# An attention kernel whose exponentials are taken over three PSUM banks at a time

## The edit

Per pair, 12 of the 18 exponentials are issued as four instructions over three banks each, and each logarithm is issued as two halves (columns 0 to 2303 and 2304 to 4615), in the order: three bins of the first unit, half, three bins, half, three bins, half of the second logarithm, three bins of the second unit, half, and the last six bins one by one. A three-bank exponential waits for its third bin and releases its three banks together. TensorE's and VectorE's code stays the same.

```diff
@@ -45,6 +45,7 @@
 BANK = 512
 OFF = [t * (t + 1) // 2 * P for t in range(NT + 1)]
 FU = OFF[NT]
+HALF = FU // 2
 FB = FU + NT
 ZW = FB + NT // 2
 VW = D + 1
@@ -94,7 +95,6 @@
     return [(g + 1, 0), (g + 1, 1)] if h else [(g, 2), (g, 3)]
 
 
-EXPS = 6
 BIN_AFTER = (5, 7, 9)
 EPS_LN = 1e-5
 ONE_EPS = float(np.float32(1.0 + 1e-7))
@@ -401,9 +401,12 @@
                 nc.scalar.copy(wT[:, HB * n:HB * (n + 1), :].rearrange("p a d -> p (a d)"),
                                PS[:, n % 2, 0:HID]).then_inc(tr_copied, 1)
 
-            def log(g, u):
-                act.wait_ge(sum_ready, unit(g, u) + 1)
-                nc.scalar.activation(Z[:, u, 0:FB], Z[:, u, 0:FB], ACT.Ln).then_inc(log_ready, 1)
+            def log(g, u, half):
+                if half == 0:
+                    act.wait_ge(sum_ready, unit(g, u) + 1)
+                    nc.scalar.activation(Z[:, u, 0:HALF], Z[:, u, 0:HALF], ACT.Ln)
+                else:
+                    nc.scalar.activation(Z[:, u, HALF:FB], Z[:, u, HALF:FB], ACT.Ln).then_inc(log_ready, 1)
 
             def roots(g, u):
                 act.wait_ge(unit_in, unit(g, u) + 1)
@@ -420,6 +423,14 @@
                     nc.scalar.activation(PT[:, u % 2, k, :], PS[:, T0 + k % NTB, :], ACT.Exp,
                                          scale=-SIGMA).then_inc(p_ready, 1)
 
+
+            def three_exps(g, u, lo, first=False):
+
+                act.wait_ge(t_ready, unit(g, u) * NB + (lo + NTB))
+                if lo == 0 and not first:
+                    act.wait_ge(pv_done, unit(g, u) - 1)
+                nc.scalar.activation(PT[:, u % 2, lo:lo + NTB, :], PS[:, T0:T0 + NTB, :], ACT.Exp,
+                                     scale=-SIGMA).then_inc(p_ready, NTB)
 
             def copy_yT(b):
                 for n in range(2):
@@ -449,14 +460,15 @@
                 nc.scalar.preload_act_table_set("natural_log_exp_and_others")
                 if first:
                     act.wait_ge(stored[1], 16 * 2 * PARTS)
+                for half in range(2):
+                    if not begin:
+                        three_exps(*prev(g, h)[0], half * NTB, first=first)
+                    if not end:
+                        log(g, 2 * h, half)
                 if not begin:
-                    exps(*prev(g, h)[0], 0, EXPS, first=first)
+                    three_exps(*prev(g, h)[0], 2 * NTB, first=first)
                 if not end:
-                    log(g, 2 * h)
-                if not begin:
-                    exps(*prev(g, h)[0], EXPS, NB, first=first)
-                if not end:
-                    log(g, 2 * h + 1)
+                    log(g, 2 * h + 1, 0)
                 if end:
 
                     act.wait_ge(e_var, 1)
@@ -464,7 +476,11 @@
                     act.wait_ge(act_s, B + 1)
                     nc.scalar.activation(rstd[:, 0:NT], sd[:, 0:NT], ACT.Exp, scale=-0.5).then_inc(e_sd, 1)
                 if not begin:
-                    exps(*prev(g, h)[1], 0, NB, first=first)
+                    three_exps(*prev(g, h)[1], 0, first=first)
+                if not end:
+                    log(g, 2 * h + 1, 1)
+                if not begin:
+                    exps(*prev(g, h)[1], NTB, NB, first=first)
                 if end:
                     copy_xn2T(0)
             act_step(0, 0, begin=True)
```

## What the kernel has to compute

```python
neg_inner = einsum('bhie,bhje->bhij', tq, tk) - einsum('bhid,bhjd->bhij', sq, sk)
dist = arccosh(maximum(neg_inner, 1.0 + 1e-07))
scores = -dist ** 2 / sqrt(D)                       # D = 8
attn = softmax(where(causal, scores, -inf), axis=-1) * spike_mask
y = einsum('bhij,bhjd->bhid', attn, v)
x = x + (y @ W_out + b_out)
x = x + ffn(layernorm(x))
```

## Where the time went without the edit

| | |
|---|---|
| median of 3 runs | 750.26 us (748.8 to 761.98) |
| profiled execution | 747.52 us |
| its span | 745.7 us |
| TensorE busy | 596.5 us (80%), mean granted clock 0.851 |
| VectorE busy | 638.0 us (86%) |
| ScalarE busy | 625.3 us (84%) |
| exponentials of the bins, ScalarE | 288, 162.2 us busy, mean 602 ns, 28.3 us idle before them |
| logarithms, ScalarE | 32, 129.7 us busy, mean 4057 ns |

### Profiler output for the unedited kernel

How to read it: one execution, slowest core, us unless ns; L and a number is a source line. 1 busy time by engine, 2 the same in 40 slices (tenths; PEclk the granted TensorE clock), 3 DMA queues, 4 the chain that set the end, 5 groups by cost and what they waited for, 6 DMA issues and landing times.

```text
span 745.7 us, 10604 instructions
## 1 busy us (share of the span) xinstructions
PE 596.5 (80%) x3478; PEld 346.0 (46%) x3513; DVE 638.0 (86%) x1161; ACT 625.3 (84%) x482; POOL 110.6 (15%) x75
## 2 busy tenths in 40 slices
PE   2626555888897988898888798879888889869997
PEld 1312213545463636363545363626363636356574
DVE  5886999899989897999899969897999898975252
ACT  1223997999989999999999989998999999995441
POOL 3027005211111020202011202020202020221000
PEclk9856555989899989898979778978898979899999
DMA  4003431000000000000000000000000000000000
GB/s 117 0 0 42 100 97 45 15 15 15 15 15 15 15 15 15 14 14 14 14 14 14 14 11 18 8 20 0 28 5 23 0 1 0 1 1 1 1 29 28
DMA packets 13561, 15.08 MB, mean 20 GB/s; under 512 B 2400, under 2 KB 7904, under 8 KB 13536
## 3 DMA queue, kind: packets, MB, share of 16 engines
q1 hardware_dynamic: 12528, 14.23, 7.1%
q10 hardware_dynamic: 1008, 0.53, 0.3%
HBM read 9.50 MB, written 4.19 MB: 18 GB/s over the span
## 4 chain that ended last, share of the span: by engine, by line
PE 37%; ACT 24%; issue 19%; DVE 16%; another core or an unknown queue 2%; DMA 2%; SPq 1%; ACTq 0%; DVEq 0%
PE PS L860 13%; ACT X L410 9%; PE PS L868 6%; ACT Z L411 5%; DVE Z L619 5%; PE PS L843 5%; PE PS L884 4%; ACT PT L420 4%; DVE Z L632 3%; PE PS L895 2%; ACT Z L406 2%; PE PS L926 2%; PE PS L937 1%; PE PS L846 1%
## 5 line engine op out<-in xcount | busy, mean ns | idle before, releaser
L619 DVE TENSOR_SCALAR_CACHE_REDUCE Z<-PS 128x512 f32<-128x512 f32 (+3 forms) x384 | 192.6, 554 | 32.2 <-PE PS L843 16.8
L860 PE MATMUL PS<-ident,Z 128*128 128x128 f32 x1152 | 187.0, 288 | 37.3 <-ACT PT L420 35.5
L420 ACT ACTIVATE PT<-PS 128x512 f32<-128x512 f32 x288 | 162.2, 602 | 28.3 <-PE PS L868 14.8
L628 DVE TENSOR_TENSOR Z<-Z,X 128x4616 f32<-128x4616 f32 x32 | 178.6, 5588 | 0.0
L860 PEld LDWEIGHTS PS<-ident,Z 128*128 128x128 f32 x1152 | 145.6, 150 | 62.9 <-ACT PT L420 40.7
L632 DVE TENSOR_TENSOR Z<-Z 128x4616 f32<-128x4616 f32 x32 | 160.1, 5004 | 1.1 <-ACT Z L406 1.1
L843 PE MATMUL PS<-Ks,Qs 64*128 64x512 bf16 (+3 forms) x384 | 132.5, 385 | 29.9 <-DVE Z L619 23.1
L884 PE MATMUL PS<-PT,Vg 128*18 128x512 f32 (+7 forms) x768 | 126.3, 682 | 29.3 <-DVE yS L639 29.3
L410 ACT ACTIVATE X<-Z,mhalf 128x4616 f32<-128x4616 f32 x32 | 132.3, 4135 | 12.8 <-DVE Z L623 12.7
L311 POOL TENSOR_TENSOR Dg<-nident,Z 128x1024 bf16<-128x1024 f32 x32 | 65.3, 2042 | 500.6 <-DVE Z L632 500.6
L411 ACT ACTIVATE Z<-Z,phalf 128x4616 f32<-128x4616 f32 x32 | 132.1, 4129 | 0.0
(11 more groups left out here) (131 smaller groups left out, 348.6 us busy)
## 6 DMA issues: line engine op xcount, KB each, us to landing
Qs<-qk_parts SPq DMA_DIRECT2D x56, 48.0 KB
Ks<-qk_parts SPq DMA_DIRECT2D x56, 48.0 KB
qk_parts<-Z SPq DMA_DIRECT2D x6, 256.0 KB, 3.8
qk_parts<-PT SPq DMA_DIRECT2D x6, 256.0 KB, 3.2
xres<-in_L_attn_x SPq DMA_DIRECT2D x4, 256.0 KB, 5.5
out<-X SPq DMA_DIRECT2D x4, 256.0 KB, 2.3
Qs<-qk_parts SPq DMA_DIRECT2D x28, 32.0 KB
Ks<-qk_parts SPq DMA_DIRECT2D x28, 32.0 KB
```

The costliest lines, as they stand in the source:

```text
L420: nc.scalar.activation(PT[:, u % 2, k, :], PS[:, T0 + k % NTB, :], ACT.Exp, scale=-SIGMA).then_inc(p_ready, 1)
L619: nc.vector.tensor_scalar(Z[:, u, own:own + w], PS[:, Z0 + i % NZB, 0:w], ONE_EPS, None, ALU.max, ALU.min, accum_out=Z[:, u, col:col + 1]) ...
L628: nc.vector.tensor_tensor(Z[:, u, 0:FB], Z[:, u, 0:FB], X[:, u % 2, :], ALU.add).then_inc(sum_ready, 1)
L860: mm(PS[:, bank, o:o + P], Z[:, u, OFF[t] + jt * P:OFF[t] + (jt + 1) * P], ident[:], is_transpose=True, start=(o == 0), stop=True, skip_gr ...
```

## A guess before measuring

The prediction took ScalarE to set the pace, losing time only to TensorE's bank refills. Losses of 2.5 us or about 1 per pair made about +25 us over 14 to 15 pairs, cut to +22: 772 us, 755 to 788 (8 in 10).

## Timing with the edit

Change in run time: +8.1%.

The changed kernel takes 813.7 us (median of 4 runs, 803.96 to 815.65) against 752.0 us for the kernel before. The ratio is 1.081, with a 95% interval of 1.069 to 1.093: 8% slower. Its profiled execution took 811.85 us, with a span of 810.0 us and a mean granted TensorE clock of 0.842 (before: 0.851). A few executions of the kernel before came out over 1.5% above its fastest, and the ratios leave them out.

What follows compares the result with a forecast made beforehand.

Steps and rivals of the forecast that it cites:

- That ScalarE sets the pace and has no idle time before: ScalarE around the change: six exponentials, a logarithm, three, a logarithm, nine run without idle time, 18.1 us in the pair.
- That hiding the refills of the banks would save about 1.2 us of ScalarE's time per pair: ScalarE's 18 exponentials: with TensorE's bank refills hidden behind half logarithms, they cost about 1.2 us less per pair.
- That the sums, the scores and VectorE's clamps slide by 2.1 us: TensorE's first-unit bins end at 6.75 us instead of 4.63; sums, scores and clamps behind them slide by 2.1 us.
- That pairs without VectorE's normalisation (every second one) lose about 1 us and the others 2.5: Net per pair: 20.6 us of ScalarE, 2.5 worse; without normalisation about 1, clamps there starting an estimated 1.4 us earlier.
- That some of the loss falls into waits already there, so 22 instead of 25 us: Whole kernel: 14 to 15 pairs lose about 25 us, existing waits absorb some, leaving +22 us.
- That the clamps might not slide and 732 us come out: Strongest opposite case: clamps stay, waits vanish, 15 pairs save 1.2 us each, 732 us; faster by over 2% had chance 0.10.

## Afterwards

### Why the prediction was wrong

The forecast was slower by some 3%, 772 us with 755 to 788; measured were 813.7 us, slower by 8%.

In a pair TensorE fills the banks for 18 exponentials (the bins), nine for each of two units, and between them computes the sums of an earlier unit and the scores of a later one, which VectorE clamps. The main cause: an exponential over three banks gives them back together, and begins only when the third is full. TensorE therefore begins to refill the first banks 0.86 us later (1.51 us after the start of a pair instead of 0.65), the sums, scores and clamps behind the first unit's bins slide, and the second unit's wide read waits for the last result of that chain. With one-bank exponentials in the new order the kernel took 758.55 us (0.4% over the kernel before on the same chip); with only the release made joint again 788.55 us (4.4%); with the full width 813.7 us (8.1%). The width with the old places of the logarithms took 812.68 us (7.7%).

- **That ScalarE sets the pace and has no idle time before:** right. It went from no idle time in a step at TensorE's full clock to 3.4 us.
- **That hiding the refills of the banks would save about 1.2 us of ScalarE's time per pair:** nearly right. At the full clock ScalarE needs 17.2 us for the exponentials and logarithms of a pair beside its 3.4 us of waiting, where it was 18.1 us: 0.9 us less. Merging itself gives little of it: three single exponentials with full banks start the next instruction after 1.43 us, the wide one after 1.35 us.
- **That the sums, the scores and VectorE's clamps slide by 2.1 us:** the mechanism held, the size was 2.7 us in both kinds of pair: the clamps start 8.7 us after the pair's start where it was 6.0, and 9.8 where it was 7.15. The forecast had the second wide read and the third right behind the half logarithms; each came 0.31 us later, since TensorE needs that much longer than the half logarithm for three bins and the hand-over.
- **That pairs without VectorE's normalisation (every second one) lose about 1 us and the others 2.5:** this step failed for the first kind. It rested on the estimate that their clamps start 1.4 us earlier and that the third bin is earlier by as much. At the full clock they lose 2.6 us (a step of 39.6 us against 37.0) and the others 2.9 (39.9). Over twelve steps that is 33 us, where 1 and 2.5 make 21. Before, in a pair of this kind that starts at 315.67 us (timelines of VectorE and TensorE):

```profile
321.67 0.29 DVE L619 TENSOR_SCALAR_CACHE_REDUCE Z<-PS 128x128 f32<-128x128 f32 x1 [0.21 <-PE PS L846]
...
326.65 0.38 PE L868 MATMUL PS<-Dg,onesb 128*128 128x256 bf16 x2
```

  The clamps start 6.0 us after the pair's start, 1.15 us earlier than in the other kind, but the third bin is done at 11.4 us, only 0.6 us earlier (364.59 less 352.64 is 11.95): TensorE's own scores and bins then set the rhythm, and the clamps wait for them.
- **That some of the loss falls into waits already there, so 22 instead of 25 us:** this step failed too, with the wrong sign, and it is the largest miss. The forecast has no term for pairs that meet TensorE's low clock. Twelve steps grew by 56.5 us, of which the regular lengths make 33 and longer steps 23. Before, such a pair took 3.8 us more than one at the full clock (busy time of the exponentials' stretch, the kernel before):

```profile
351.35:370.77 19.42, 17.39 (x123) 12.48 (x123) 17.01 (x32) 19.00 (x21) 0.40 (x1) 1.00 0.04 13
425.39:448.64 23.25, 20.43 (x111) 13.88 (x112) 17.10 (x32) 19.14 (x21) 0.43 (x1) 0.78 0.04 10
```

  After, bins, sums and scores lie in the chain that holds ScalarE, and the same stretch took 28.10 us at a granted clock of 0.76 against 22.05 at 1.00, 6.0 us more, some 0.3 of it because it is of the kind with normalisation. Eight of twelve steps were over 1 us longer than at the full clock, where it had been three of twelve.
- **That the clamps might not slide and 732 us come out:** they did slide. Putting the sums and the first scores ahead of the late bins on TensorE took the changed kernel to 775.73 us, and even then the fourth wide read waited 1.55 us. Some 32 of the 38 us that this won in twelve steps are long steps that are gone; only 6 are shorter regular ones.

A low mean clock alone is not the cause: the one-bank kernel in the new order ran its profiled execution at 0.835, lower than the changed kernel's 0.842, and cost 0.4%. It counts where the low clock falls: while the exponentials ran it was 1.00 in four of the changed kernel's twelve steps and 0.71 to 0.93 in the eight long ones. Whether the longer waits of TensorE for its banks also move it into worse places is suggested by the rows, and was not isolated. In one pair of the changed kernel TensorE had idled 2.97 us for its banks, and the four transposes behind took 1.11 us, at the full clock 0.66. In the pair of 28.10 us TensorE had idled 1.67, 1.60 and 0.73 us for banks to be freed when its 512-column score pieces went to 0.60 us each from 0.39, that is from its level of 2.4 to that of 1.2 GHz. The Trainium skill, in "TensorE: Matmul & The Clock Gate", section "What's actually happening", says that the throttled clock is the default and activity releases it; these rows agree with that in direction.

### What to carry to other kernels

Where a producer refills the banks that a consumer reads, the width of the read is also the size of the hand-over. Before merging reads over several banks, add up two prices: the release of the first bank that comes later, and the wait for the last; then follow what stands behind the refill in the producer's order. Merging saved 0.08 us per three full banks here and cost 2.6 to 2.9 us per pair. And a sum over a chain that runs through TensorE needs its low-clock price too, since slack that covers the low clock before may be used up after: here 23 of 56.5 us.

### What the runs showed of the hardware

Back to back, one exponential over 128 x 1536 from three PSUM banks takes 1451 ns and the next instruction starts after 1.35 us; a single one over 128 x 512 takes 599 to 602 ns, and the next starts after 0.48 us. The next instruction thus starts 0.10 us before the wide one ends and 0.12 us before a single one does, and three merged into one gain 0.08 us.

In the changed kernel a low TensorE clock cost time only where another engine waited for TensorE: ScalarE's roots took 17.56 us at a granted clock of 0.71 and of 0.81, the exponentials 22.05 us at 1.00 and 28.10 us at 0.76.

The Trainium skill, in "ScalarE: Activation LUTs", section "What ACT_TABLE_LOAD costs", puts an activation with immediate scale and bias at 186 ns plus 0.833 ns per element and the overlap of two in a row at about 93 ns. The durations agree within 2% (613 ns and 1466 ns, estimates by the page). The overlap was some 0.12 us for the single exponentials here, so merging gained less than an estimate by the page's figures, 0.19 us, has it: 0.08 us.
